# A perceiver block on one core: normalisations wholly on GpSimd, copies of turned rows on ScalarE, one subtraction for the lower parts

## The chip, the cores and the metric

The kernel runs on one core of a Trainium2 chip. The metric is the device time of one execution in microseconds, the median of several runs. The engines are TensorE (PE; its weight loads are PEld), VectorE (DVE), ScalarE (ACT), GpSimd (POOL) and SyncE (SP), which issues most DMAs. Each engine works through its own queue in order; semaphores order the engines among each other.

## The reference, cut to what matters

Four layers of cross attention with a feed-forward part, for a batch of four, then a self attention and a mixture of experts. The inputs are x (4, 128, 128), a context (4, 2048, 128), a side input (4, 128, 2048) and a mask.

```python
x = layernorm(x)
for i in range(4):                                  # layers
    n = norm(x)                                     # (x - mean) / (sqrt(var) + 1e-6)
    q, k, v = n @ Wq[i], ctx @ Wk[i], ctx @ Wv[i]   # 16 heads of 64
    bias = relu(side[..., None] @ Wth[i] + bth[i]) @ Wto[i] + bto[i] + mask   # 32 hidden units
    w = softmax(q @ k.T / 8 + bias)                 # 128 x 2048 for each head
    x = x + (w @ v) @ Wo[i]
    x = x + relu(norm(x) @ Wf1[i] + bf1[i]) @ Wf2[i] + bf2[i]
x = x0 + norm(x)
x = x + self_attention(layernorm(x)); x = x + experts(layernorm(x))
```

## The kernel before, in words

A prologue (to about 140 us) merges weights, turns the context into fp16 parts and builds the first bias. Then 16 steps run, one for each pair of a layer and a batch element (step s is layer s // 4, element s % 4), to about 2014 us. Self attention and experts follow to the end. Step 0 is called FIRST, step 15 LAST, the others MID. The change touches the 16 steps alone.

A step has 16 heads j. For each head the following is done. TensorE makes the scores of 128 rows against 2048 context positions in two halves (L381). VectorE, in negative_maximum (L637, L638), adds the bias to a half, writes it to probs[:, j % 2] and keeps the running maximum; negmax joins the halves (L674). ScalarE takes the exponential in place (L556). GpSimd casts the result to fp16 (upper_of, L284), then subtracts this upper part from the fp32 values to get a lower fp16 part (lower_of, L293), in two halves of 1024 columns with one semaphore each, lower_first and lower_part. SyncE turns the upper and the lower part by a DMA transpose (turn, L237). TensorE multiplies the turned parts of two heads with the context (mix, L404), ScalarE evicts the result (mix_t, L552), TensorE projects it (L427), and the pair is added to the row sum: six of the eight pairs by ScalarE (L516) and GpSimd (add_pair, L306; base, L311 and L313), two by VectorE (add_head, L616).

Beside this each head j of step s builds two of the 32 hidden units of the bias of step s + 1: ScalarE makes unit m (unit_of, L503), VectorE adds it into ps_g (add_unit, L600), the first one with the mask in place of ps_g; for odd m a quarter of the columns is added by TensorE (add_quarter, L417). In the order of VectorE a head is: h0 (first half of the maximum), unit 2j, h1 (second half), negmax, unit 2j + 1, small work. In the order of ScalarE it is: unit 2j + 1, small work, unit 2j + 2, for odd j mix_t, exponential of head j. In LAST no units are built.

What order there is between GpSimd and VectorE: probs and part have two buffers, j % 2. h0 of head j waits for lower_first of head j - 2, h1 for lower_part of head j - 2. The cast of head j waits for the exponential, and for the transposes of head j - 2.

Small products share one PSUM bank, ps_m, in slots named by the head in which TensorE issues them. The table SMALL says for each slot which engine empties it, "v" VectorE or "a" ScalarE; semaphores small_out_v and small_out_a count them, and small_count gives the count to wait for. Slot 2 turns the normalised rows x_n of the next step into x_t (L454, copy L645), slots 4, 8, 12 and 0 make the queries from it; slots 6 and 20 turn f_n into f_t (L457, copy L645), slots 10 and 14 (21 and 22 in LAST) are the feed-forward part.

Normalisations: w = 0 is that of the next step's queries, w = 1 that of the feed-forward part. VectorE takes the moments (moments_of, L583 and L586): for w = 0 at head 9, for w = 1 at head 4 after the last head of the step before was added. GpSimd takes the root (root, L299): for w = 0 at the start of head 11, behind the mask's operation (L343, end of head 10); for w = 1 between the cast and the lower part of head 4. VectorE then does the rest (normalise, L574, L576, L578): for w = 0 at head 13 (x_n), for w = 1 at head 5 (f_n); in LAST the final one comes behind slot 19.

Of the kernel before, what the change touches and what calls it, by code (L numbers as in the profile page):

```python
# [13 lines left out]
T = 2048  # L14
# [26 lines left out]


SMALL = {
    FIRST: {0: "v", 2: "v", 4: "v", 5: "a", 7: "a", 8: "v", 9: "a", 11: "a", 12: "v", 13: "a", 15: "a"},
    MID: {0: "v", 1: "v", 2: "v", 3: "v", 4: "v", 5: "a", 6: "v", 7: "a", 8: "v", 9: "a", 10: "a",
          11: "a", 12: "v", 13: "a", 14: "v", 15: "a"},
    LAST: {0: "v", 1: "v", 3: "v", 5: "a", 6: "v", 7: "a", 9: "a", 10: "a", 11: "a", 13: "a", 14: "v",
           15: "a", 17: "v", 19: "v", 20: "v", 21: "a", 22: "v"},
}
QUERY_SLOTS = (4, 8, 12, 0)  # L50
LAST_SLOTS = 23
# [25 lines left out]
def perceiver(nc, a, out):  # L77

    xq, xk, xv, xo = (a["L0_xattn_" + n] for n in ("Wq", "Wk", "Wv", "Wo"))
    score_dram = nc.dram_tensor("score_weights", (L, 128, NH, 128), F32, kind="Internal").ap()  # L80
    value_dram = nc.dram_tensor("value_weights", (L, 128, NH, 128), F32, kind="Internal").ap()
    parts_dram = nc.dram_tensor("ctx_parts", (B, 128, 2, NB, 128), F16, kind="Internal").ap()
    x_dram = a["x"].rearrange("b f d -> f b d")
    ctx_dram = a["ctx_1024"].rearrange("b (k p) d -> b p k d", p=128)
    side_dram = a["fside_BxSxS2_0"]
    mask_dram = a["mask_Bx1x1xS2_ff0"].rearrange("b o n t -> (b o n) t")

    with ExitStack() as top:
        def sem(name):
            return top.enter_context(nc.semaphore(name))  # L90

        def sbuf(ctx, name, shape, dtype=F32):
            return ctx.enter_context(nc.sbuf_tensor(name, shape, dtype))

        def psum(ctx, name, shape):
            return ctx.enter_context(nc.psum_tensor(name, shape, F32))

        x_all = sbuf(top, "x_all", [128, B, D])
        ident = sbuf(top, "ident", [128, 128])
        ones = sbuf(top, "ones", [128, 128])  # L100
        half = sbuf(top, "half", [128, 3])
        stats = sbuf(top, "stats", [128, B, 6])
        moments = sbuf(top, "moments", [128, B, 2])
        dev = sbuf(top, "dev", [128, B])
        rdev = sbuf(top, "rdev", [128, B])

        with ExitStack() as mem:
            cross_attention(nc, a, top, mem, sem, sbuf, psum, locals())
        with ExitStack() as mem:
            self_attention_and_experts(nc, a, out, top, mem, sem, sbuf, psum, locals())  # L110


def cross_attention(nc, a, top, mem, sem, sbuf, psum, g_):
# [60 lines left out]
    max_ready = sem("max_ready")  # L174
    exp_ready = sem("exp_ready")
    upper_part = sem("upper_part")
    lower_first, lower_part = sem("lower_first"), sem("lower_part")
    upper_turned = sem("upper_turned_even"), sem("upper_turned_odd")
    lower_turned = sem("lower_turned_even"), sem("lower_turned_odd")
    side_next = sem("side_next")  # L180
# [6 lines left out]
    xn_ready = sem("xn_ready")  # L187
    fn_ready = sem("fn_ready")
    mom_ready = sem("query_moments"), sem("ffn_moments")
    sd_ready = sem("query_sd"), sem("ffn_sd")  # L190
    dve_step = sem("dve_step")
    w_score_in, w_value_in = sem("w_score_in"), sem("w_value_in")
    ctx_next, ffn_in = sem("ctx_next"), sem("ffn_in")
# [33 lines left out]
    def _(sp):  # L227
        def turn(kind, s, j, lower):

            if lower:  # L230
                sp.wait_ge(lower_first, at(s, NH, j + 1))
                sp.wait_ge(lower_part, at(s, NH, j + 1))
            else:
                if kind != FIRST or j >= 4:
                    sp.wait_ge(mixing, at(s, PAIRS, j // 2 - 1))
                sp.wait_ge(upper_part, at(s, NH, j + 1))
            sp.dma_start_transpose(probs_t[:, (j // 2) % 2, lower, :, j % 2, :], part[:, j % 2, lower, :]).then_inc(  # L237
                (lower_turned if lower else upper_turned)[j % 2], 16)
# [39 lines left out]
    def _(pool):  # L278
# [7 lines left out]
        def lower_of(kind, s, j):  # L286

            pool.wait_ge(upper_part, at(s, NH, j + 1))
            if kind != FIRST or j >= 2:
                pool.wait_ge(lower_turned[j % 2], at(s, 8 * NH, 16 * (j // 2)))  # L290
            for lo, done in ((0, lower_first), (T // 2, lower_part)):
                hi = lo + T // 2
                pool.tensor_tensor(part[:, j % 2, 1, lo:hi], probs[:, j % 2, lo:hi], part[:, j % 2, 0, lo:hi],  # L293
                                   ALU.subtract).then_inc(done, 1)

        def root(w, n):

            pool.wait_ge(mom_ready[w], n)
            pool.tensor_tensor(sd[:, w:w + 1], mom[:, w, 1:2], half[:, 0:1], ALU.pow).then_inc(sd_ready[w], 1)  # L299

        def add_pair(s, p):

# [17 lines left out]
        def body(kind, s, par):  # L320
            if kind == FIRST:
                for n in range(QUARTERS):
                    diagonal(0, n)
                root(0, 1)
            for j in range(NH):
                if j == 11 and s + 1 < STEPS - 1:
                    root(0, s + 2)
                if j == 0 and kind != FIRST:
                    add_pair(s - 1, 5)
                    base(s - 1)  # L330
# [4 lines left out]
                if j in (8, 10, 12, 14):  # L335
                    add_pair(s, (j - 6) // 2)
                upper_of(kind, s, j)
                if j == 4 and kind != FIRST:
                    root(1, s)
                lower_of(kind, s, j)  # L340
                if j == 10 and s + 2 < STEPS:
                    pool.wait_ge(mask_loaded, at(s, 16, 48))
                    pool.tensor_scalar(mask[:, :], mask[:, :], gw(s + 2, 3 * K), Q_UP, ALU.add, ALU.mult).then_inc(mask_ready, 1)  # L343
            if kind == LAST:
                add_pair(s, 5)
                base(s)
                root(1, s + 1)

        steps(body)

# [1 line left out]
    def _(pe):  # L352
# [78 lines left out]
        def queries(kind, s, j, group):  # L431
            if kind == MID and j == 4:
                pe.wait_ge(w_score_in, 16 * ((s + 1) // B))
            if j == 4:

                pe.wait_ge(small_out_v, small_count(kind, s, 2, "v"))
            for i in range(4):
                mm = pe.matmul(ps_m[:, i * 128:(i + 1) * 128], w_score[:, 4 * group + i, :], x_t[:, :],  # L438
                               start=True, stop=True)
# [2 lines left out]
        def small_product(kind, s, j):  # L442
# [15 lines left out]
            elif j in (10, 21):  # L458

                pe.wait_ge(ffn_in, 48 * ((s - 1 + (j == 21)) // B + 1))  # L460
                pe.wait_ge(small_out_v, small_count(kind, s, 6 if j == 10 else 20, "v"))
                for c in range(FC):
                    mm = pe.matmul(ps_m[:, c * 128:(c + 1) * 128], wf1[:, c * 128:(c + 1) * 128], f_t[:, :],
                                   start=True, stop=True)
# [28 lines left out]
    def _(act):  # L493
# [25 lines left out]
        def take(kind, s, j):  # L519
# [42 lines left out]
    def _(dve):  # L562
# [6 lines left out]
        def settle():  # L569

            dve.wait_ge(dve_step, done[0])

        def normalise(w, src, dst, ready):
            chain(dve.tensor_scalar(rs[:, w:w + 1], sd[:, w:w + 1], NORM_EPS, None, ALU.add))  # L574
            settle()
            chain(dve.reciprocal(rs[:, w:w + 1], rs[:, w:w + 1]))  # L576
            settle()
            dve.tensor_scalar(dst[:, :], src, mom[:, w, 0:1], rs[:, w:w + 1],  # L578
                              ALU.subtract, ALU.mult).then_inc(ready, 1)

        def moments_of(w, rows):

# [41 lines left out]
        def negative_maximum(s, par, j, h, lo):  # L624

            if h == 0 and (s or j >= 2):
                dve.wait_ge(lower_first, at(s, NH, j - 1))
            elif s or j >= 2:
                dve.wait_ge(lower_part, at(s, NH, j - 1))
            dve.wait_ge(scored, at(s, 2 * NH, 2 * j + 1 + h))  # L630
            if h == 0 and (s or j):
# [8 lines left out]

        def take(kind, s, j):

            if j in (2, 6, 20):
                dve.wait_ge(small, small_count(kind, s, j))
                dve.tensor_copy((x_t if j == 2 else f_t)[:, :], ps_m[:, 0:128]).then_inc(small_out_v, 1)  # L645
            elif j in (14, 22):
                dve.wait_ge(small, small_count(kind, s, j))
                dve.tensor_tensor(x_all[:, (s + (3 if j == 14 else 0)) % B, :],
                                  ps_m[:, 0:128], x_mid[:, :], ALU.add).then_inc(small_out_v, 1)
# [15 lines left out]
        def body(kind, s, par):  # L665
            more = kind != LAST
            for j in slots(kind):
# [14 lines left out]
                if kind == FIRST and j == 1:  # L682
                    dve.wait_ge(sd_ready[0], 1)
                    normalise(0, x_all[:, 1, :], x_n, xn_ready)
                if j == 13 and s + 1 < STEPS - 1:
                    dve.wait_ge(sd_ready[0], s + 2)
                    normalise(0, x_all[:, (s + 2) % B, :], x_n, xn_ready)
                if kind != FIRST and j == 5:
                    dve.wait_ge(sd_ready[1], s)
                    normalise(1, x_mid[:, :], f_n, fn_ready)  # L690
# [8 lines left out]
                if j == 19:  # L699
                    dve.wait_ge(sd_ready[1], s + 1)  # L700
                    normalise(1, x_mid[:, :], f_n, fn_ready)

        steps(body)

# [1 line left out]
def prologue(nc, a, mem, sem, sbuf, psum, v):  # L706
# [12 lines left out]
    with ExitStack() as tmp:  # L719
# [95 lines left out]
        def _(pool):  # L815
# [5 lines left out]
            pool.wait_ge(consts, 5)  # L821
# [28 lines left out]

        @block.tensor
        def _(pe):
            pe.wait_ge(consts, 6)
# [618 lines left out]
```

## Time and profile before

| what | value |
|---|---|
| time, median of 3 runs | 2198.34 us (2197.49 to 2204.91) |
| profiled execution: its time, its span | 2199.02 us, 2197.2 us |
| PE busy | 1962.5 us (89%) |
| DVE busy | 1938.9 us (88%) |
| ACT busy | 1777.6 us (81%) |
| POOL busy | 1778.8 us (81%) |
| mean granted TensorE clock | 0.964 |

The shares are means over the prologue, the 16 steps and the tail. The time runs from the first to the last instruction; a stage is read by the busy time of the engines in its own window, and by what ended the idle time before an instruction. The steps are regular to some hundredths of a microsecond, so one step read in order of time stands for the others of its kind.

### The profile page before, as it was taken

How to read it: one execution, taken by the hardware profiler on the slowest of the kernel's cores; microseconds unless marked ns; L12 is line 12 of the kernel's file. 1: busy time of each engine (PE TensorE's matmuls, PEld its weight loads, DVE VectorE, ACT ScalarE, POOL GpSimd, SP SyncE). 2: the span in 40 equal slices, each digit the busy share in tenths (PEclk: the TensorE clock that was granted, in tenths of full speed). 3: DMA queues.
4: the chain of work that ended last, by engine and by line, in shares of the span. 5: the costliest groups of instructions: out<-in, count | busy, mean ns of one | idle time of the engine just before them, and what ended most of it. 6: DMA issues, size and time to landing. Idle time of an engine off the chain costs nothing. (4 is left out here: it accounts for less than half of the span.)

```text
span 2197.2 us, 34414 instructions
## 1 busy us (share of the span) xinstructions
PE 1962.5 (89%) x12305; PEld 1295.9 (59%) x12305; DVE 1938.9 (88%) x2911; ACT 1777.6 (81%) x1721; POOL 1778.8 (81%) x1025
## 2 busy tenths in 40 slices
PE   3769899999999999999999999989998999987779
PEld 3745555565656565655655565656565656655567
DVE  6989999999999999999999999999999999842541
ACT  5879888998989898988998898989898889742343
POOL 3438989999999889998999899989899898996200
PEclk8679999999999999999999999999999999998789
DMA  6739898999999989989898989999898989886300
GB/s 209 275 108 172 153 185 165 182 167 196 173 183 182 173 174 162 188 168 185 161 195 159 189 164 182 168 179 185 171 193 161 187 140 175 154 163 116 87 1 6
DMA packets 1100894, 359.03 MB, mean 163 GB/s; under 512 B 1075310, under 2 KB 1087284, under 8 KB 1092404
## 3 DMA queue, kind: packets, MB, share of 16 engines
q1 hardware_dynamic: 1096316, 356.61, 81.9%
q8 instruction: 99, 1.62, 0.3%
q10 hardware_dynamic: 4408, 0.22, 0.1%
q14 instruction: 71, 0.58, 0.1%
HBM read 75.47 MB, written 12.85 MB: 40 GB/s over the span
## 5 line engine op out<-in xcount | busy, mean ns | idle before, releaser
L503 ACT ACTIVATE unit<-side,gw_all 128x2048 f32<-128x2048 f32 x480 | 1003.1, 2090 | 169.1 <-DVE ps_g L600 165.9
L293 POOL TENSOR_TENSOR part<-probs,part 128x1024 f16<-128x1024 f32 x512 | 1111.3, 2192 | 20.7 <-DMA probs_t<-part 1.7
L600 DVE SCALAR_TENSOR_TENSOR ps_g<-unit,gw_all,ps_g 128x1536 f32<-128x1536 f32 x450 | 937.0, 2082 | 0.0
L404 PE MATMUL ps_u<-probs_t,ctx_h 128*128 128x256 f16 x6144 | 759.6, 274 | 47.8 <-DMA probs_t<-part 47.6
L381 PE MATMUL ps_s<-ctx_t,q_t 128*128 128x512 f16 x2976 | 730.2, 382 | 62.7 <-DVE tops L638 60.4
L404 PEld LDWEIGHTS ps_u<-probs_t,ctx_h 128*128 128x128 f16 x6144 | 598.8, 98 | 239.2 <-issue 78.7
L638 DVE CUSTOM_DVE_ANT_0 probs<-ps_s,bias 128x1024 f32<-128x1024 f32 x496 | 605.2, 1220 | 32.8 <-issue 24.7
L284 POOL CAST part<-probs 128x2048 f16<-128x2048 f32 x256 | 484.4, 1892 | 123.0 <-ACT probs L556 119.2
L381 PEld LDWEIGHTS ps_s<-ctx_t,q_t 128*128 128x128 f16 x2976 | 271.6, 98 | 475.2 <-DVE tops L638 179.0
L556 ACT ACTIVATE probs<-probs,negmax 128x2048 f32<-128x2048 f32 x256 | 510.3, 1993 | 39.1 <-DVE negmax L674 38.9
L417 PE MATMUL ps_g<-unit,diag 128*128 128x512 f32 x450 | 232.4, 598 | 10.7 <-DVE ps_g L600 10.7
L427 PE MATMUL ps_m<-w_value,mix_t 128*128 128x128 f32 x512 | 85.2, 290 | 20.9 <-DVE q_t L655 20.4
L990 DVE SCALAR_TENSOR_TENSOR bias_sum<-first_unit,gw_all,bias_sum 128x2048 f32<-128x2048 f32 x30 | 89.1, 2971 | 4.2 <-ACT first_unit L958 3.4
L427 PEld LDWEIGHTS ps_m<-w_value,mix_t 128*128 128x128 f32 x512 | 69.6, 197 | 32.2 <-DVE q_t L655 27.9
L637 DVE MEMSET pace<- 128x1 f32 x512 | 30.2, 59 | 61.7 <-PE ps_s L381 29.6
L552 ACT ACTIVATE mix_t<-ps_u 128x256 f32<-128x256 f32 x128 | 47.0, 367 | 41.4 <-PE ps_u L404 41.4
L417 PEld LDWEIGHTS ps_g<-unit,diag 128*128 128x128 f32 x450 | 68.1, 191 | 18.9 <-issue 16.5
L958 ACT ACTIVATE first_unit<-side,gw_all 128x2048 f32<-128x2048 f32 x32 | 67.0, 2100 | 14.4 <-DVE bias_sum L990 14.4
L1115 POOL TENSOR_TENSOR rdev<-dev,half 128x4 f32<-128x4 f32 x3 | 3.1, 1019 | 82.5 <-DVE dev L1396 77.5
L438 PE MATMUL ps_m<-x_t,w_score 128*128 128x128 f32 x488 | 64.7, 275 | 0.0
L516 ACT ACTIVATE y_part<-ps_m,rsum 128x128 f32<-128x128 f32 x160 | 49.1, 358 | 18.2 <-PE ps_m L427 18.2
L674 DVE TENSOR_SCALAR negmax<-tops 128x1 f32<-128x1 f32 x256 | 54.9, 215 | 9.1
(199 smaller groups left out, 1405.8 us busy)
## 6 DMA issues: line engine op xcount, KB each, us to landing
side<-in_fside_BxSxS SPq DMA_DIRECT2D x16, 1024.0 KB, 7.4
mask<-in_mask_Bx1x1xS_ff SPq DMA_DIRECT2D x16, 1024.0 KB, 6.7
ctx_h<-ctx_parts SPq DMA_DIRECT2D x15, 1024.0 KB, 6.4
probs_t<-part SPq DMA_TRANSPOSE x512, 4.5
ctx_parts<-ctx_h SPq DMA_DIRECT2D x4, 1024.0 KB, 6.6
score_weights<-w_score SPq DMA_DIRECT2D x4, 1024.0 KB, 4.4
value_weights<-w_value SPq DMA_DIRECT2D x4, 1024.0 KB, 4.8
w<-in_L_ffn_w SPq DMA_DIRECT2D x16, 256.0 KB
```

Source lines behind the costliest of these rows:

```text
L284: pool.tensor_copy(part[:, j % 2, 0, :], probs[:, j % 2, :]).then_inc(upper_part, 1)
L293: pool.tensor_tensor(part[:, j % 2, 1, lo:hi], probs[:, j % 2, lo:hi], part[:, j % 2, 0, lo:hi], ALU.subtract).then_inc(done, 1)
L381: mm = pe.matmul(dst[:, c * 512:(c + 1) * 512], q_t[:, q_part, j, :], ctx_t[:, c_part, bcol + lo:bcol + lo + 512], start=(q_part, c_part) ...
L404: mm = pe.matmul(out, ctx_h[:, of % 2, c_part, k, :], probs_t[:, pair % 2, p_part, k, :, :].rearrange("p h f -> p (h f)"), start=k == 0 an ...
L417: pe.matmul(ps_g[:, REST:T], diag[:, j, :], unit[:, m % 2, REST:T], start=False, stop=True, skip_group_check=True).then_inc(quarter_added, 1)
L427: mm = pe.matmul(ps_m[:, i * 128:(i + 1) * 128], mix_t[:, i * 128:(i + 1) * 128], w_value[:, head + i, :], start=True, stop=True)
L503: act.activation(unit[:, m % 2, :], side[:, lo:lo + T], ACT.Relu, scale=gw(to, k), bias=gw(to, K + k)).then_inc(unit_ready, 1)
L556: act.activation(probs[:, j % 2, :], probs[:, j % 2, :], ACT.Exp, scale=-1.0, bias=negmax[:, j % 2:j % 2 + 1], accum_out=sums[:, j:j + 1]) ...
L600: dve.scalar_tensor_tensor(out=bias[:, 1 - par, :] if m == K - 1 else ps_g[:, 0:hi], in0=unit[:, m % 2, 0:hi], scalar=gw(s + 1, 2 * K + m) ...
L638: dve.tensor_tensor_reduce(probs[:, j % 2, lo:lo + T // 2], src[:, 0:T // 2], bias[:, par, lo:lo + T // 2], -1.0 / Q_UP, HIGH, ALU.add, AL ...
L958: act.activation(first_unit[:, k % 2, :], side[:, 0:T], ACT.Relu, scale=gw_all[:, k:k + 1], bias=gw_all[:, K + k:K + k + 1]).then_inc(firs ...
L990: dve.scalar_tensor_tensor(out=bias[:, 0, :] if k == K - 1 else bias_sum[:, :], in0=first_unit[:, k % 2, :], scalar=gw_all[:, 2 * K + k:2 ...
```

## The change

Four things change in the 16 steps. The root becomes norm: GpSimd takes the root, adds epsilon, takes the power -1 and writes the normalised rows, each operation behind a wait on the one before; VectorE's normalise and its waits for sd_ready are gone. For w = 0 the place stays head 11, ahead of its cast; for w = 1 it moves from between cast and lower part of head 4 to behind the lower part of head 4. The copies of slots 2, 6 and 20 move from VectorE's list to ScalarE's. The two halves of lower_of become one operation of 2048 columns with one semaphore, lower_part. h0 of head j waits for lower_part of head j - 2, h1 for nothing of GpSimd.

```diff
 SMALL = {
-    FIRST: {0: "v", 2: "v", 4: "v", 5: "a", 7: "a", 8: "v", 9: "a", 11: "a", 12: "v", 13: "a", 15: "a"},
-    MID: {0: "v", 1: "v", 2: "v", 3: "v", 4: "v", 5: "a", 6: "v", 7: "a", 8: "v", 9: "a", 10: "a",
+    FIRST: {0: "v", 2: "a", 4: "v", 5: "a", 7: "a", 8: "v", 9: "a", 11: "a", 12: "v", 13: "a", 15: "a"},
+    MID: {0: "v", 1: "v", 2: "a", 3: "v", 4: "v", 5: "a", 6: "a", 7: "a", 8: "v", 9: "a", 10: "a",
           11: "a", 12: "v", 13: "a", 14: "v", 15: "a"},
...
         def turn(kind, s, j, lower):
 
             if lower:
-                sp.wait_ge(lower_first, at(s, NH, j + 1))
                 sp.wait_ge(lower_part, at(s, NH, j + 1))
...
             pool.wait_ge(upper_part, at(s, NH, j + 1))
             if kind != FIRST or j >= 2:
                 pool.wait_ge(lower_turned[j % 2], at(s, 8 * NH, 16 * (j // 2)))
-            for lo, done in ((0, lower_first), (T // 2, lower_part)):
-                hi = lo + T // 2
-                pool.tensor_tensor(part[:, j % 2, 1, lo:hi], probs[:, j % 2, lo:hi], part[:, j % 2, 0, lo:hi],
-                                   ALU.subtract).then_inc(done, 1)
-
-        def root(w, n):
+            pool.tensor_tensor(part[:, j % 2, 1, :], probs[:, j % 2, :], part[:, j % 2, 0, :],
+                               ALU.subtract).then_inc(lower_part, 1)
+
+        n_norm = [0]
+
+        def norm(w, n, src, dst, ready):
 
             pool.wait_ge(mom_ready[w], n)
-            pool.tensor_tensor(sd[:, w:w + 1], mom[:, w, 1:2], half[:, 0:1], ALU.pow).then_inc(sd_ready[w], 1)
+            pool.tensor_tensor(sd[:, w:w + 1], mom[:, w, 1:2], half[:, 0:1], ALU.pow).then_inc(norm_step, 1)
+            pool.wait_ge(norm_step, n_norm[0] + 1)
+            pool.tensor_scalar(sd[:, w:w + 1], sd[:, w:w + 1], NORM_EPS, None, ALU.add).then_inc(norm_step, 1)
+            pool.wait_ge(norm_step, n_norm[0] + 2)
+            pool.tensor_tensor(rs[:, w:w + 1], sd[:, w:w + 1], half[:, 3:4], ALU.pow).then_inc(norm_step, 1)
+            pool.wait_ge(norm_step, n_norm[0] + 3)
+            n_norm[0] += 3
+            pool.tensor_scalar(dst[:, :], src, mom[:, w, 0:1], rs[:, w:w + 1], ALU.subtract, ALU.mult).then_inc(ready, 1)
...
             for j in range(NH):
                 if j == 11 and s + 1 < STEPS - 1:
-                    root(0, s + 2)
+                    norm(0, s + 2, x_all[:, (s + 2) % B, :], x_n, xn_ready)
...
                 upper_of(kind, s, j)
+                lower_of(kind, s, j)
+                if j == 0 and kind == FIRST:
+                    norm(0, 1, x_all[:, 1, :], x_n, xn_ready)
                 if j == 4 and kind != FIRST:
-                    root(1, s)
-                lower_of(kind, s, j)
+                    norm(1, s, x_mid[:, :], f_n, fn_ready)
...
+            elif j in (2, 6, 20):
+                act.activation((x_t if j == 2 else f_t)[:, :], ps_m[:, 0:128], ACT.Copy).then_inc(small_out_a, 1)
             else:
                 scaled_pair(kind, s, j)
...
-        def normalise(w, src, dst, ready):
-            chain(dve.tensor_scalar(rs[:, w:w + 1], sd[:, w:w + 1], NORM_EPS, None, ALU.add))
-            settle()
-            chain(dve.reciprocal(rs[:, w:w + 1], rs[:, w:w + 1]))
-            settle()
-            dve.tensor_scalar(dst[:, :], src, mom[:, w, 0:1], rs[:, w:w + 1],
-                              ALU.subtract, ALU.mult).then_inc(ready, 1)
...
         def negative_maximum(s, par, j, h, lo):
 
             if h == 0 and (s or j >= 2):
-                dve.wait_ge(lower_first, at(s, NH, j - 1))
-            elif s or j >= 2:
                 dve.wait_ge(lower_part, at(s, NH, j - 1))
```

## Rows read from the trace of the kernel before

**Rows 1.** Busy us in steps 4 and 15: window, length; PE, PEld, DVE, ACT, POOL.

```profile
612.10:728.10 116.00, 109.28 (x693) 69.38 (x690) 114.03 (x173) 104.99 (x94) 107.00 (x58) 1.00 0.92 182
...
1902.30:2014.30 112.00, 96.28 (x671) 66.83 (x669) 48.45 (x131) 42.86 (x60) 109.28 (x62) 0.98 0.90 163
```

**Rows 2.** Timeline of step 4, heads 5 to 9 (start us, us, engine, line, operation).

```profile
648.40 1.23 DVE L638 CUSTOM_DVE_ANT_0 probs<-ps_s,bias 128x1024 f32<-128x1024 f32 x1
...
656.25 1.22 DVE L638 CUSTOM_DVE_ANT_0 probs<-ps_s,bias 128x1024 f32<-128x1024 f32 x1
...
657.40 2.35 DVE L600 SCALAR_TENSOR_TENSOR ps_g<-unit,gw_all,ps_g 128x2048 f32<-128x2048 f32 x1
...
662.79 1.22 DVE L638 CUSTOM_DVE_ANT_0 probs<-ps_s,bias 128x1024 f32<-128x1024 f32 x1
...
665.97 4.24 POOL L293 TENSOR_TENSOR part<-probs,part 128x1024 f16<-128x1024 f32 x2
...
669.53 1.22 DVE L638 CUSTOM_DVE_ANT_0 probs<-ps_s,bias 128x1024 f32<-128x1024 f32 x1
...
672.77 4.25 POOL L293 TENSOR_TENSOR part<-probs,part 128x1024 f16<-128x1024 f32 x2
...
676.07 1.22 DVE L638 CUSTOM_DVE_ANT_0 probs<-ps_s,bias 128x1024 f32<-128x1024 f32 x1
```

**Rows 3.** Timeline of step 4, VectorE behind the units of head 5.

```profile
654.93 0.15 DVE L574 TENSOR_SCALAR rs<-sd 128x1 f32<-128x1 f32 x1
...
655.58 0.17 DVE L695 RECIPROCAL rsum<-sums 128x4 f32<-128x4 f32 x1
```

**Rows 4.** Timeline of step 4, heads 11 to 13, GpSimd and VectorE.

```profile
697.59 2.00 POOL L343 TENSOR_SCALAR mask<-mask,gw_all 128x2048 f32<-128x2048 f32 x1
...
700.04 1.91 POOL L284 CAST part<-probs 128x2048 f16<-128x2048 f32 x1
...
702.03 2.14 POOL L293 TENSOR_TENSOR part<-probs,part 128x1024 f16<-128x1024 f32 x1
...
704.21 1.22 DVE L638 CUSTOM_DVE_ANT_0 probs<-ps_s,bias 128x1024 f32<-128x1024 f32 x1 [0.56 <-issue]
...
710.73 0.15 DVE L574 TENSOR_SCALAR rs<-sd 128x1 f32<-128x1 f32 x1
...
713.10 0.17 DVE L695 RECIPROCAL rsum<-sums 128x4 f32<-128x4 f32 x1
```

**Rows 5.** Groups by line, costliest first (count, busy us, mean ns, idle before).

```profile
L516 ACT ACTIVATE y_part<-ps_m,rsum 128x128 f32<-128x128 f32 x160 | 49.1, 358 | 18.2 <-PE ps_m L427 18.2
...
L838 POOL TENSOR_TENSOR ctx_h<-ctx_n,ctx_h 128x2048 f16<-128x2048 f32 x4 | 24.0, 6008 | 0.3
...
L578 DVE TENSOR_SCALAR x_n<-x_all,mom,rs 128x128 f32<-128x128 f32 x15 | 24.0, 1600 | 0.5
...
L317 POOL TENSOR_TENSOR diag<-ident,gw_all 128x128 f32<-128x128 f32 x60 | 23.6, 403 | 31.2 <-POOLq L719 31.2
...
L299 POOL TENSOR_TENSOR sd<-mom,half 128x1 f32<-128x1 f32 x31 | 17.1, 553 | 19.4 <-DVE mom L586 19.4
```

**Rows 6.** Timeline of step 4, head 0: VectorE and GpSimd.

```profile
613.29 3.14 DVE L600 SCALAR_TENSOR_TENSOR ps_g<-unit,gw_all,mask 128x2048 f32<-128x2048 f32 x1
...
614.36 6.17 POOL L293 TENSOR_TENSOR part<-probs,part 128x1024 f16<-128x1024 f32 x2
...
624.22 4.24 POOL L293 TENSOR_TENSOR part<-probs,part 128x1024 f16<-128x1024 f32 x2
...
626.68 1.22 DVE L638 CUSTOM_DVE_ANT_0 probs<-ps_s,bias 128x1024 f32<-128x1024 f32 x1
```

**Rows 7.** Timeline of step 5, TensorE at head 3.

```profile
758.92 2.72 PE L404 MATMUL ps_u<-probs_t,ctx_h 128*128 128x256 f16 x12 [2.83 <-DMA probs_t<-part]
```

**Rows 8.** Waits (engine and line, waited for, us in total, times, longest).

```profile
PE ps_u L404 <- DMA probs_t<-part: 47.6, 35, 7.1
...
DVE pace L637 <- POOL part L293: 2.0, 2, 1.1
```

More of the change, by code:

```diff
@@ L43 @@
 SMALL = {
-    FIRST: {0: "v", 2: "v", 4: "v", 5: "a", 7: "a", 8: "v", 9: "a", 11: "a", 12: "v", 13: "a", 15: "a"},
-    MID: {0: "v", 1: "v", 2: "v", 3: "v", 4: "v", 5: "a", 6: "v", 7: "a", 8: "v", 9: "a", 10: "a",
+    FIRST: {0: "v", 2: "a", 4: "v", 5: "a", 7: "a", 8: "v", 9: "a", 11: "a", 12: "v", 13: "a", 15: "a"},
+    MID: {0: "v", 1: "v", 2: "a", 3: "v", 4: "v", 5: "a", 6: "a", 7: "a", 8: "v", 9: "a", 10: "a",
           11: "a", 12: "v", 13: "a", 14: "v", 15: "a"},
-    LAST: {0: "v", 1: "v", 3: "v", 5: "a", 6: "v", 7: "a", 9: "a", 10: "a", 11: "a", 13: "a", 14: "v",
-           15: "a", 17: "v", 19: "v", 20: "v", 21: "a", 22: "v"},
+    LAST: {0: "v", 1: "v", 3: "v", 5: "a", 6: "a", 7: "a", 9: "a", 10: "a", 11: "a", 13: "a", 14: "v",
+           15: "a", 17: "v", 19: "v", 20: "a", 21: "a", 22: "v"},
 }
@@ L100, in perceiver @@
         ones = sbuf(top, "ones", [128, 128])
-        half = sbuf(top, "half", [128, 3])
+        half = sbuf(top, "half", [128, 4])
         stats = sbuf(top, "stats", [128, B, 6])
@@ L176, in cross_attention @@
     upper_part = sem("upper_part")
-    lower_first, lower_part = sem("lower_first"), sem("lower_part")
+    lower_part = sem("lower_part")
     upper_turned = sem("upper_turned_even"), sem("upper_turned_odd")
@@ L189, in cross_attention @@
     mom_ready = sem("query_moments"), sem("ffn_moments")
-    sd_ready = sem("query_sd"), sem("ffn_sd")
+    norm_step = sem("norm_step")
     dve_step = sem("dve_step")
@@ L323, in body @@
                     diagonal(0, n)
-                root(0, 1)
             for j in range(NH):
                 if j == 11 and s + 1 < STEPS - 1:
-                    root(0, s + 2)
+                    norm(0, s + 2, x_all[:, (s + 2) % B, :], x_n, xn_ready)
                 if j == 0 and kind != FIRST:
@@ L346, in body @@
                 base(s)
-                root(1, s + 1)
+                norm(1, s + 1, x_mid[:, :], f_n, fn_ready)
         steps(body)
@@ L434, in queries @@
             if j == 4:
-                pe.wait_ge(small_out_v, small_count(kind, s, 2, "v"))
+                pe.wait_ge(small_out_a, small_count(kind, s, 2, "a"))
             for i in range(4):
@@ L460, in small_product @@
                 pe.wait_ge(ffn_in, 48 * ((s - 1 + (j == 21)) // B + 1))
-                pe.wait_ge(small_out_v, small_count(kind, s, 6 if j == 10 else 20, "v"))
+                pe.wait_ge(small_out_a, small_count(kind, s, 6 if j == 10 else 20, "a"))
                 for c in range(FC):
@@ L641, in take @@
         def take(kind, s, j):
[L643 to L646, printed above, removed]
+            if j in (14, 22):
                 dve.wait_ge(small, small_count(kind, s, j))
@@ L681, in body @@
                     moments_of(0, x_all[:, (s + 2) % B, :])
[L682 to L690, printed above, removed]
                 if j % 4 == 1 and j in SMALL[kind] and j < 20:
@@ L698, in body @@
                         take(kind2, s2, j2)
-                if j == 19:
-                    dve.wait_ge(sd_ready[1], s + 1)
-                    normalise(1, x_mid[:, :], f_n, fn_ready)
         steps(body)
@@ L820, in _ @@
             pool.memset(half[:, 2:3], Q_UP).then_inc(consts, 1)
-            pool.wait_ge(consts, 5)
+            pool.memset(half[:, 3:4], -1.0).then_inc(consts, 1)
+            pool.wait_ge(consts, 6)
             pool.affine_select(out=ident[:, :], in_=ident[:, :], compare_op=ALU.not_equal, fill=1.0, base=0,
@@ L852, in _ @@
         def _(pe):
-            pe.wait_ge(consts, 6)
+            pe.wait_ge(consts, 7)
             for n, (what, i, w, c) in enumerate(fills):
```

## The prediction, made before the changed kernel was run

> **What bounds the kernel now.** I read first the busy time by stage, then the order of work of step 4, then the price of each operation that is moved. Names: h0(j) is the first half of VectorE's maximum of head j (L638, it writes probs), exp(j) ScalarE's exponential (L556), cast(j) and lower(j) GpSimd's two operations on that head (L284, L293); lower(j) is two halves now.
>
> Step 4 takes 116.0 us, in which VectorE is busy 114.0, GpSimd 107.0, ScalarE 105.0 [rows 1]: VectorE has 2 us to spare, GpSimd 9. Step 15 is different: no units are added, and GpSimd is busy 109.3 of 112.0. So the steps 0 to 14 go by VectorE's pace, step 15 by GpSimd's.
>
> But VectorE also waits for GpSimd, by a hair. h0(j+2) overwrites the buffer of probs that lower(j) reads. Today it waits for the first half only. In [rows 2] h0(8) starts at 669.53 while lower(6) runs from 665.97 to 670.21: VectorE begins 0.68 us before the second half has ended. This overlap is what the change takes away. The loop from one h0 to the h0 two heads on: h0(6) starts at 656.25 and lower(6) ends at 670.21, 13.96 later. For odd heads ScalarE evicts the mix ahead of exp(j), and the loop is longer: h0(7) at 662.79, the end of lower(7) at 677.02, 14.23. Without small work in between VectorE does a head in 6.54 (h0(8) to h0(9)), two in 13.1: less than the loop.
>
> **The change, part by part.**
>
> *Off VectorE.* At head 5 epsilon, reciprocal and f_n go: 654.93 to 655.58, 0.65 us [rows 3]. At head 13 the same for x_n: 710.73 to 713.10, 2.37 us [rows 4], because x_n takes 2.05 there instead of 0.35. By the sum of [rows 5], 24.0 us for 15, eleven of them are long and four short; in the order of time the short ones are the first and those of steps 2, 6 and 10. The two copies are worth about 0.21 each (h0(7) to h0(8) takes 6.74, h0(8) to h0(9) 6.54 [rows 2]). That is 3.4 us in a step with a long x_n, and some 44 us in all (11 x 2.37 + 4 x 0.65 + 14 x 0.65 + 29 x 0.21) if nothing else moved.
>
> *One subtraction for two.* A half takes 2.14 [rows 4], the pair 4.24 [rows 2]. The whole size stands in the prologue: 128x2048, 6.01 us [rows 5], as I read it with the same delay in front as lower(15), which takes 6.17 where a pair takes 4.24, so 1.93 more [rows 6]. 6.01 - 1.93 = 4.08, and I take that: 0.16 saved per head. Bounds: 4.24 (nothing saved) and 3.84 (the start-up saved is no more than a whole operation of 128 columns, 0.40 [rows 5]). Its price is the wait: h0(j+2) now waits for all of lower(j). The maximum's instruction stands at the head of VectorE's queue; behind it are the additions of units, for which ScalarE waits, and the next half of the scores on TensorE. The new loop is 13.96 - 0.16 + 0.04 (from the end of the first half of lower(11), 704.17, to h0(13), 704.21 [rows 4]) = 13.84 for even heads, 14.11 for odd ones.
>
> *Onto GpSimd.* Each normalisation keeps its root (0.55 [rows 5]) and gains an addition on one column (0 to the 0.55 of the root, which is one column too; 0.25 taken, the middle), a second power (0.55), the operation on 128 columns (0.12, a sixteenth of the mask's 2.00 on 2048 [rows 4], to the 0.40 of two inputs; 0.30 taken, nearer to the latter, which is as wide), and three waits on itself of 0.08 (cast(11) ends 701.95, lower(11) starts 702.03 [rows 4]): 1.35, between 0.9 and 1.75. For x_n it stands ahead of cast(11), right behind the mask; for f_n behind lower(4), where GpSimd idles in front of cast(5) anyway (its 9 spare us of [rows 1]), so nothing.
>
> *Onto ScalarE.* Two copies of 128 columns a step, 0.36 each by [rows 5], ahead of an addition's unit. ScalarE has 11 us to spare in a step [rows 1]; I cost them at nothing. Without that cover 30 copies would cost 11 us.
>
> Now step 4, in three places.
> (a) Head 0. lower(15) is 1.93 late, then come add_pair, base and cast(0); lower(0) runs from 624.22 to 628.46, and h0(2) started at 626.68 [rows 6]. With both subtractions 0.16 shorter lower(0) ends at 628.14 and h0(2) starts at 628.18: +1.5; 0.1 of it comes back by head 4. **+1.4.**
> (b) Heads 5 to 9. From h0(5), 648.40, to h0(9), 676.07, are 27.67 [rows 2]; two odd loops take 28.22. The 0.65 and 0.21 that VectorE saves here go into the wait. **+0.55.**
> (c) Heads 11 to 14. Mask, root and cast lead to lower(11) at 702.03, and h0(13) already waits for its first half. Now it starts at 702.03 - 0.16 + 1.35 = 703.22 and ends at 707.30; h0(13) moves from 704.21 to 707.34, +3.1. The 2.37 of x_n come back behind it, and one more odd loop costs 0.35. **+1.1.**
> Together +3.05 for steps 4, 8 and 12: 9.2. Steps 2, 6 and 10 have a short x_n, so 0.65 comes back and not 2.37: 4.8 each, 14.3. In the seven odd steps TensorE stands at head 3 for transposes that queue behind the step's loads (in step 5 it starts the mix at 758.92 after 2.83 idle and is held again [rows 7]; 47.6 us in all [rows 8]); those depend on lower(0) and lower(1), which end no later than now, so (a) vanishes in that stall: 1.65 each, 11.6. Step 14 has no x_n on either side: (a), (b), and up to 2.1 for the second half of a lower(11) behind the mask, 4.1. Step 0 lacks (a), and its norm of x_n delays cast(1) by some 0.8: 2.4. Sum +41.6. Step 15 goes by GpSimd, 16 x 0.16 = -2.5. The last normalisation of f_n lies on the path: 0.25 + 0.55 + 0.30 for 0.65, with the slower copy +0.6. In all +39.7: from 2199.0 (span 2197.2 plus 1.8 around it) to 2238.7. The median of the runs shown is 0.7 below the profiled one, so **2238**.
>
> **The rivals.**
> *A, no change (0.15): the wait moves into stalls that are there anyway.* As (a) does in the odd steps, (b) and (c) could vanish in stalls on transposes and scores; a kernel with later lower parts would also lose part of the 47.6 us of [rows 8]. If 34 of these went, the time would be 2205. Against it: in step 4 VectorE is busy 114.0 of 116.0, so there is hardly a stall to hide in.
> *B, faster (0.10): the single subtraction is much cheaper than two halves.* Each us off it takes away 8 loops x 14 steps and 16 heads of step 15, 128 us, so it decides at 4.08 - 39.7/128 = 3.77. At 3.4 the loops (13.2 and 13.4) are about VectorE's own pace: (a) is +0.7, (b) -0.9, (c) 0; with steps 2, 6, 10 at +1.5, the odd ones at -0.9 and 13 us off step 15 about 2183. Against it: 128 columns take 0.40 in all [rows 5], so no half holds 0.47 us of start-up.
> *C, slower still (0.07): a lock.* The first addition of a step reads unit and mask; it took 3.14 where its likes take 2.35 and lower(15) behind it 1.93 longer [rows 2, 6]: the two exclude each other. Now VectorE comes first, behind cast(15). If h0(0) comes some 0.8 us later against cast(15), lower(15) comes first, and the addition waits up to 4.08: 14 x (4.08 - 0.79) less the 14 x 1.93 that GpSimd no longer loses, +19, 2257.
> The Trainium skill (SBUF — State Buffer, "SBUF: two separate sides") has it as a rule: GpSimd and a VectorE operation with two SBUF inputs share a pair of ports as a lock, held for the whole instruction by the one that starts first. By that rule one long instruction locks for twice as long as a half; the trace agrees so far as the 3.14 and 6.17 go, and C is what it would give.
>
> **How the numbers follow.** The forecast has 0.68. Its own bounds: 0.24 less or 0.16 more for the subtraction (112 loops: -27, +18), the normalisation between 0.9 and 1.75 (15 times: -7, +6), half of the copies in the open (+6): 2204 to 2268. This range reaches down past A's 2205 and holds C's 2257. Left out are B and the nearer half of A. Runs tell a change from none at about 0.5%, 2187 to 2209: faster 0.10, same 0.14, slower 0.76.
>
> **What would show it.** Right: lower parts of about 4.08; idle time of VectorE in front of L637 put down to the lower part, some 5 to 7 us a step, against 2.0 in all now [rows 8]; VectorE's busy time down by about 3 us a step while the step grows; two heads from h0 to h0 never under 13.8; 2 to 3 us in front of head 13. Wrong: a subtraction under 3.77; odd steps that grow as much as even ones (then (a) isn't absorbed); a normalisation that takes over 2 us on GpSimd, or idle time of VectorE in front of the units, which would point to the copies.

## The result, and the profile after

The changed kernel takes 2247.02 us (median of 4 runs, 2242.86 to 2249.38) against 2198.57 before: a ratio of 1.0212, 95% interval 1.0188 to 1.0237. The forecast was 2238 in a range of 2204 to 2268. The profiled execution has a span of 2244.9 us, 47.7 more than before. All 47.7 lie between h0(0) of step 0 and h0(0) of step 15; from there to the end it is 295.0 us against 294.9.

Busy time by engine, the first part of the page after the change:

```profile
PE 1979.6 (88%) x12305; PEld 1299.1 (58%) x12305; DVE 1897.5 (85%) x2787; ACT 1783.2 (79%) x1752; POOL 1793.4 (80%) x863
```

VectorE works 41 us less (1938.9 before), ScalarE 6 and GpSimd 15 more, and the kernel is slower. Step 4 alone (window, length, then busy us of PE, PEld, DVE, ACT and POOL, granted clock, DMA share, GB/s):

```profile
624.84:745.20 120.36, 110.73 (x692) 69.85 (x690) 111.30 (x163) 105.32 (x95) 107.90 (x48) 0.99 0.89 175
```

Against step 4 in [rows 1] it is 4.4 us longer, with VectorE busy 2.7 less: VectorE, which had 2 us to spare, now stands idle for 9. What it waits for stands in the view of waits (engine, line, waited for: us in total, times, longest):

```profile
ACT unit L510 <- DVE ps_g L601: 224.2, 196, 4.2
DVE probs L637 <- issue: 160.3, 121, 4.9
...
PE ps_s L388 <- DVE tops L637: 137.8, 169, 3.6
...
PE ps_u L411 <- DMA probs_t<-part: 20.4, 13, 6.8
```

The profile names no releaser for the second row ("issue"). The order of time does: in 149 of the 254 later heads h0(j) starts within 0.1 us of the end of lower(j-2), in 134 of them 0.04 us after it (5 within 0.1 us before the change). So the row is the wait for the lower part; it read 25.5 us before. ScalarE's wait for units rises with it (165.9 before) and TensorE's for the maxima (60.4), while TensorE's wait for transposes falls from the 47.6 of [rows 8].

The groups by line (count, busy us, mean ns, idle before) with the new prices; L290 and L305 answer to [rows 2, 5]:

```profile
L290 POOL TENSOR_TENSOR part<-probs,part 128x2048 f16<-128x2048 f32 x256 | 1074.0, 4195 | 20.6
...
L298 POOL TENSOR_TENSOR sd<-mom,half 128x1 f32<-128x1 f32 x31 | 17.7, 570 | 14.1 <-DVE mom L587 14.1
L302 POOL TENSOR_TENSOR rs<-sd,half 128x1 f32<-128x1 f32 x31 | 17.5, 564 | 2.6
...
L305 POOL TENSOR_SCALAR x_n<-x_all,mom,rs 128x128 f32<-128x128 f32 x15 | 12.0, 802 | 1.6
...
L300 POOL TENSOR_SCALAR sd<-sd 128x1 f32<-128x1 f32 x31 | 7.1, 230 | 2.9
```

Step 4, heads 11 to 14, the place of [rows 4] (start us, us, engine, line; in brackets the idle time before and its releaser):

```profile
712.46 1.97 POOL L350 TENSOR_SCALAR mask<-mask,gw_all 128x2048 f32<-128x2048 f32 x1
...
714.39 0.57 POOL L298 TENSOR_TENSOR sd<-mom,half 128x1 f32<-128x1 f32 x1
715.06 0.23 POOL L300 TENSOR_SCALAR sd<-sd 128x1 f32<-128x1 f32 x1
...
715.38 0.56 POOL L302 TENSOR_TENSOR rs<-sd,half 128x1 f32<-128x1 f32 x1
...
716.04 0.80 POOL L305 TENSOR_SCALAR x_n<-x_all,mom,rs 128x128 f32<-128x128 f32 x1
716.79 1.89 POOL L283 CAST part<-probs 128x2048 f16<-128x2048 f32 x1
...
718.77 4.08 POOL L290 TENSOR_TENSOR part<-probs,part 128x2048 f16<-128x2048 f32 x1
...
722.89 1.22 DVE L637 CUSTOM_DVE_ANT_0 probs<-ps_s,bias 128x1024 f32<-128x1024 f32 x1 [3.74 <-issue]
...
724.17 2.74 PE L388 MATMUL ps_s<-ctx_t,q_t 128*128 128x512 f16 x6 [3.23 <-DVE tops L637]
...
726.71 1.84 PE L411 MATMUL ps_u<-probs_t,ctx_h 128*128 128x256 f16 x12
726.96 1.22 DVE L637 CUSTOM_DVE_ANT_0 probs<-ps_s,bias 128x1024 f32<-128x1024 f32 x1 [0.57 <-issue]
```

From 714.39 to 716.79 the norm holds GpSimd for 2.40 us, where the root alone held it for 0.55. lower(11) ends at 722.85 and h0(13) starts at 722.89, after 3.74 us of VectorE's idle time. TensorE has stood still for 3.23 us by then, and its next six score matmuls take 2.74 us where six take 1.47 elsewhere.

The 2.74 us have their reason in the granted clock. Three of the 14 places behind that idle time, the same view as of step 4 above:

```profile
724.17:727.17 3.00, 3.00 (x9) 1.22 (x10) 2.43 (x3) 0.75 (x1) 2.92 (x2) 0.50 0.91 170
...
1087.23:1090.23 3.00, 3.00 (x19) 1.98 (x20) 3.00 (x3) 0.76 (x1) 2.92 (x2) 1.00 0.91 169
1207.23:1210.23 3.00, 3.00 (x19) 1.98 (x20) 3.00 (x3) 0.75 (x1) 2.92 (x2) 1.00 0.91 170
```

In the first TensorE was granted half its speed (1.2 of 2.4 GHz) and began 9 matmuls in 3 us, in the others 19 at full speed. Of the 14 steps with a norm of x_n, each with 3.2 to 3.6 us of idle time in this place, 11 show a drop (0.50 to 0.66) and 3 none.

### The profile page after: what moved, and what is told of

Same layout as the page of the kernel before. It is cut to its first block and busy times, and to the rows that moved or that the text cites. A ratio compares the mean times of both kernels' runs of the same rounds, so it can differ in the third digit from the quotient of the medians.

```text
span 2244.9 us, 33649 instructions
## 1 busy us (share of the span) xinstructions
PE 1979.6 (88%) x12305; PEld 1299.1 (58%) x12305; DVE 1897.5 (85%) x2787; ACT 1783.2 (79%) x1752; POOL 1793.4 (80%) x863
## 5 line engine op out<-in xcount | busy, mean ns | idle before, releaser
L290 POOL TENSOR_TENSOR part<-probs,part 128x2048 f16<-128x2048 f32 x256 | 1074.0, 4195 | 20.6
L388 PE MATMUL ps_s<-ctx_t,q_t 128*128 128x512 f16 x2976 | 739.5, 385 | 139.6 <-DVE tops L637 137.8
L424 PEld LDWEIGHTS ps_g<-unit,diag 128*128 128x128 f32 x450 | 69.1, 194 | 18.4 <-issue 15.8
L445 PEld LDWEIGHTS ps_m<-x_t,w_score 128*128 128x128 f32 x488 | 59.3, 192 | 1.4
L312 POOL TENSOR_TENSOR y_acc<-y_acc,y_part 128x256 f32<-128x256 f32 x80 | 58.4, 730 | 0.0
```

Source lines behind the costliest of these rows:

```text
L290: pool.tensor_tensor(part[:, j % 2, 1, :], probs[:, j % 2, :], part[:, j % 2, 0, :], ALU.subtract).then_inc(lower_part, 1)
L388: mm = pe.matmul(dst[:, c * 512:(c + 1) * 512], q_t[:, q_part, j, :], ctx_t[:, c_part, bcol + lo:bcol + lo + 512], start=(q_part, c_part) ...
L424: pe.matmul(ps_g[:, REST:T], diag[:, j, :], unit[:, m % 2, REST:T], start=False, stop=True, skip_group_check=True).then_inc(quarter_added, 1)
```

## The experiments

All ran beside the kernel before. Ratios are to it, with their 95% intervals; its median was 2200.5 to 2203.1 us beside these runs and 2198.57 beside the changed kernel, so where a time and a ratio differ, the ratio counts.

### Is it the wait?

**e1_halves**: the changed kernel with its subtraction in two halves again.

```diff
-pool.tensor_tensor(part[..., :], probs[..., :], part[..., :], ALU.subtract).then_inc(lower_part, 1)
+for lo, done in ((0, lower_first), (T // 2, lower_part)): ...   # h0 waits for lower_first
```

> The changed kernel with the lower part in two halves again, h0 waiting for the first half alone; normalisations and copies stay moved. Theory (the wait for the whole subtraction costs the time): the loops from h0 to h0 two heads on fall below VectorE's own pace again, and what is left is 3.4 us a step off VectorE against some 2.4 us of normalisation ahead of cast(11): about 2188 us, between 2180 and 2199. Rival N (the normalisations on GpSimd cost it, 2.4 us each): the time stays within 10 us of the changed kernel's 2247. Rival S (the copies on ScalarE): the same, over 2235.

Measured 2202.66 us, 1.0006 [0.9990, 1.0021]. The slowdown is gone, so the one subtraction is needed for it. But nothing is gained from VectorE's lighter load, which I had expected.

**e9_halves_full_wait**: the same two halves, but h0 waits for the second.

```diff
-dve.wait_ge(lower_first, at(s, NH, j - 1))
+dve.wait_ge(lower_part, at(s, NH, j - 1))
```

> The changed kernel with its subtraction cut in two halves again, but h0 waits for the second half, not the first. The price on GpSimd is two instructions of about 2.05 instead of one of 4.08 (0.04 to 0.05 more a head), the wait is the changed kernel's. Theory (it is the wait, not the form of the instruction): as slow as the changed kernel or a little slower, 2246 to 2260. Rival (the single long instruction itself slows others, by the port it holds for 4.08 us at a stretch): 2203 to 2225.

Measured 2272.88 us, 1.0319 [1.0296, 1.0342], beyond my upper end. Its wait and its two halves (group by line, 512 of them):

```profile
DVE probs L640 <- issue: 191.4, 157, 5.2
```

```profile
L293 POOL TENSOR_TENSOR part<-probs,part 128x1024 f16<-128x1024 f32 x512 | 1110.1, 2189 | 20.6
```

Only the wait of h0 differs from e1_halves (h1, which follows it, needs none of its own then), and that is 70 us. It is the wait and not the form of the instruction: the single instruction, 36 us cheaper in all (1110.1 against 1074.0), even wins back 26 us (2272.9 against 2247.0). Part of these 26 us is the clock: the place behind the idle time shows a drop in all 14 steps here (0.50 to 0.69), in 11 of the changed kernel. In e1_halves the same row of waits reads 58.4 us, 28 times.

**e2_merge_only**: the kernel before with the one subtraction and its wait, and nothing else.

> The kernel before with nothing changed but the one subtraction and its one semaphore. Theory: two heads take 13.8 to 14.1 us at least and the wait at head 2, at heads 7 to 9 and at head 13 comes without any time given back by VectorE: about 2242 us. Rivals N and S: 0.16 us saved for each head that GpSimd paces, 2195 to 2199.

Measured 2217.24 us, 1.0076 [1.0053, 1.0098]: neither the theory's 2242 nor no change. The subtraction with its wait, alone, is a third of the loss. One reason that it isn't more stands in the group of VectorE's x_n:

```profile
L575 DVE TENSOR_SCALAR x_n<-x_all,mom,rs 128x128 f32<-128x128 f32 x15 | 5.8, 385 | 0.5
```

Fifteen take 5.8 us, where the kernel before needs 24.0 [rows 5]: h0(13) comes later, and x_n no longer meets GpSimd's subtraction. From h0(11) to the next step's h0(0) step 8 takes 37.9 us in both kernels. The Trainium skill (SBUF — State Buffer, "SBUF: two separate sides") says of such an operation that in its fast two-port modes it and GpSimd take a shared pair of ports in turn, and the later one is blocked for the whole of the other; 1600 ns against 385 on the mean agrees.

The other reasons: the seven odd steps do not grow at all (3.8 us shorter together), and from h0(0) of step 15 on the kernel takes 3.3 us less (291.6 against 294.9).

### Which part is the rest?

**e7_merge_copies**: the changed kernel with its norms back on VectorE.

> The changed kernel without its moved normalisations: one subtraction, copies on ScalarE, norms on VectorE as before. Theory (costs add up: the merged subtraction alone +19, the copies nothing): 2212 to 2222, so that the norms are the other 25 to 35 us of the changed kernel. Rival (the copies cost under the merged subtraction, where ScalarE's exponentials are on the chain exp, cast, subtraction, h0): 2226 to 2236.

**e6_norm_only**: the kernel before with the two norms on GpSimd, halves and VectorE's copies kept.

> The kernel before with the two normalisations alone moved to GpSimd, at the changed kernel's places (x_n's ahead of the cast of head 11, f_n's after the subtraction of head 4); the subtraction stays in two halves, the copies stay on VectorE. Theory (the wait for the whole subtraction is what makes GpSimd's time count; without it GpSimd has slack): the norms cost nothing here, 2194 to 2206. Rival (the halves kernel came out at 2203 because norms that cost and copies that gain cancelled): 2210 to 2220 here, and the copies alone then come out at 2180 to 2192.

**e8_copies_only**: the kernel before with the copies of x_t and f_t on ScalarE.

> The kernel before with the copies of x_t and f_t on ScalarE and nothing else. Theory (both engines have room around heads 4, 8, 10): no change, 2194 to 2204. Rival (VectorE's freed time is worth something, and the norms ate it in the halves kernel): 2180 to 2192. Second rival (the copy waits on ScalarE behind exponentials of 3.5 us each, and TensorE's next slot waits for it): 2206 to 2216.

| kernel | subtraction | norms | copies | us | ratio |
|---|---|---|---|---|---|
| before | halves | VectorE | VectorE | 2198.57 | 1 |
| e8_copies_only | halves | VectorE | ScalarE | 2202.88 | 0.9996 [0.9979, 1.0013] |
| e6_norm_only | halves | GpSimd | VectorE | 2204.78 | 1.0011 [0.9995, 1.0028] |
| e1_halves | halves | GpSimd | ScalarE | 2202.66 | 1.0006 [0.9990, 1.0021] |
| e2_merge_only | one | VectorE | VectorE | 2217.24 | 1.0076 [1.0053, 1.0098] |
| e7_merge_copies | one | VectorE | ScalarE | 2213.55 | 1.0056 [1.0038, 1.0074] |
| changed | one | GpSimd | ScalarE | 2247.02 | 1.0212 [1.0188, 1.0237] |

The copies cost nothing in either row. The norms cost nothing measurable beside halves, and some 33 us beside the one subtraction (2247.0 against 2213.6): the two parts of the change are not additive. GpSimd's time counts only where VectorE waits for all of it.

### What makes a norm so dear?

**e4_norm_late**: the changed kernel with x_n's norm at the start of head 14.

```diff
-if j == 11 and s + 1 < STEPS - 1:
+if j == 14 and s + 1 < STEPS - 1:
     norm(0, s + 2, x_all[:, (s + 2) % B, :], x_n, xn_ready)
```

> The changed kernel with x_n's normalisation moved from the start of head 11, right behind the mask, to the start of head 14, where GpSimd stood idle for 1.56 us. Theory: the 3 us wait in front of h0(13) shrinks to under 1 us, some 1 us comes back as a delay of cast(14): 15 to 20 us less than the changed kernel, about 2229. If only the subtraction's wait counts and the place of the normalisation does not: within 4 us of 2247.

Measured 2223.05 us, 1.0100 [1.0076, 1.0124]: 24 of the 33 us are x_n's place behind the mask and ahead of cast(11), the drops of the clock that follow there included. The wait does not vanish, it moves: the next step's h0(0) now waits for lower(14) (VectorE idle for 1.77 us at the end of step 4), TensorE stands still there for 2.3 to 2.6 us, and 9 of 14 steps have a drop behind it (0.50 to 0.71).

**e10_norm_shorter** and **e11_norm_longer**: the norm with one power, and with its rows written twice.

```diff
-sd = var ** 0.5;  sd = sd + NORM_EPS;  rs = sd ** -1.0      # three instructions of GpSimd
+rs = var ** -0.5                                            # e10: one, without the epsilon
...
+pool.tensor_scalar(dst[:, :], src, mom[:, w, 0:1], rs[:, w:w + 1], ALU.subtract, ALU.mult)   # e11: once more
```

> The changed kernel with a shorter normalisation: one power of -1/2 in place of power 1/2, addition of the epsilon and power -1 (the epsilon is left out). By the changed kernel's rows (0.57, 0.23, 0.56 us and 0.08 between each) that is 0.95 us less in each of the two norms. Theory (a third to a half of x_n's price is TensorE's clock: in 11 of 14 steps of the changed kernel TensorE idles 3.2 to 3.6 us ahead of head 13's second half and comes back at a granted 0.50 to 0.66): the idle time shrinks to some 2.3 us, the drops are gone (13 us), and 0.95 us less at head 13 and at head 5 give 6 to 16 more: 2218 to 2229. Rival (each us of the norm counts for itself, no clock): 2232 to 2240.

> The changed kernel with the normalised rows written twice, so each norm is about 0.88 us longer on GpSimd. Theory: TensorE's idle time ahead of head 13's second half grows to some 4.1 us, the granted clock drops behind it in all 14 steps instead of 11, and the norm's own length counts once at head 13 and half at heads 5 to 9: 2259 to 2272. Rival (GpSimd's slack takes most of it up at head 14): 2249 to 2256.

Measured 2223.03 us, 1.0093 [1.0069, 1.0118], and 2274.86, 1.0329 [1.0308, 1.0350]. 0.95 us off a norm is worth 24 us, 0.88 us on it cost 28 (by the ratios both are 26): 24 is 1.7 us a step, more than the norm lost. Step 4 of e10_norm_shorter, the counterpart of the rows at 722.89 and 724.17:

```profile
716.23 1.22 DVE L633 CUSTOM_DVE_ANT_0 probs<-ps_s,bias 128x1024 f32<-128x1024 f32 x1 [2.79 <-issue]
...
717.51 1.47 PE L384 MATMUL ps_s<-ctx_t,q_t 128*128 128x512 f16 x6 [2.27 <-DVE tops L633]
```

and two of its windows behind that idle time:

```profile
717.51:720.51 3.00, 3.00 (x19) 1.97 (x20) 3.00 (x3) 0.75 (x1) 2.92 (x2) 1.00 0.90 169
...
1433.23:1436.23 3.00, 3.00 (x9) 1.22 (x10) 2.43 (x3) 0.76 (x1) 2.92 (x2) 0.50 0.91 169
```

The idle time is 2.25 to 2.64 now, as expected, but the drops are not all gone: 7 of 14 steps still have one, 11 in the changed kernel, all 14 in e11_norm_longer (0.50 to 0.71, after 4.1 to 4.5 us). Sorting the steps by what they were granted separates the two causes. From the starts of h0 in the order of time, us behind h0(11), all odd steps and steps 4, 8 and 12 (the others have a shorter stretch at the mask):

| kernel | h0(13) | next h0(0), granted 1.00 | next h0(0), after a drop | steps with a drop |
|---|---|---|---|---|
| e7_merge_copies | 15.8 | 37.9 to 38.2 | | none |
| e10_norm_shorter | 16.7 | 38.2 to 38.5 | 39.0 to 39.5 | 7 of 14 |
| changed | 17.7 | 39.15 (two steps) | 39.9 to 41.2 | 11 of 14 |
| e11_norm_longer | 18.6 | | 41.0 to 42.2 | 14 of 14 |

Down the second column h0(13) moves by 0.9 us for each 0.9 of norm. At a granted 1.00 the first 0.9 costs 0.3 at the end of the step, since head 13 leaves some room, and the next costs a full 1.0. A drop costs 0.7 to 2.1 on top. In the changed kernel x_n's norm thus costs 14 x 1.28 (39.15 less 37.87) = 18 us of waiting, and the drops add 12.5 (ten steps against 39.15, or 39.49 for steps like 2; step 0, which has no counterpart, left out). With 3.3 us behind the start of step 15 (295.0 against 291.7) that is 33.8; the two spans differ by 32.7.

### Why is VectorE's freed time worth nothing?

**e5_halves_late**: e1_halves with x_n's norm at head 14.

> Both: halves again and x_n's normalisation at head 14. Theory: VectorE's pace for most heads, 2180 to 2188 us, no slower than the halves alone. If the place of the normalisation doesn't matter once h0 waits for the first half only: the same as the halves alone within 3 us.

Measured 2200.95 us, 1.0000 [0.9984, 1.0016]: the expected gain isn't there. The waits of e1_halves show where the time of its lighter VectorE goes:

```profile
PE ps_u L414 <- DMA probs_t<-part: 59.0, 44, 7.1
DVE probs L642 <- issue: 58.4, 28, 4.2
...
DVE pace L641 <- PE ps_s L391: 40.2, 56, 4.3
```

Before, these rows read 47.6, 25.5 and 29.6. In its profiled execution the steps 0 to 14 take 1756.0 us instead of 1757.8, and from step 15 on it takes 300.5 instead of 294.9; where those 5.6 us come from stays open. I tried the first row.

**e12_weights_later**: the kernel before with the feed-forward weights of steps 1, 5, 9 and 13 loaded behind head 3's upper transpose.

```diff
-            if kind != FIRST and (s - 1) % B == 0:      # ahead of head 0's transposes
+                if j == 3 and kind != FIRST and (s - 1) % B == 0:      # behind turn(kind, s, 3, 0)
                     ...  # wf1, wf2, bf2 as before
```

> The kernel before with the feed-forward weights of steps 1, 5, 9 and 13 loaded behind the transposes of head 3 instead of ahead of head 0's. Theory (in those steps TensorE waits for the turned probabilities of heads 0 to 2, up to 2.8 us at a time, because the load of 0.5 MB runs ahead of them beside the 1 MB of the next units' input; those steps take 119 to 120 us, the plain ones 115): 2182 to 2192. Rival (the stall moves to heads 4 to 6 with the load, or these steps are longer for something else): 2194 to 2204.

Measured 2184.56 us, 0.9917 [0.9896, 0.9939]: faster than both kernels. Steps 1, 5, 9 and 13 take 117.8, 116.3, 116.0 and 116.0 us instead of 120.0, 120.4, 119.4 and 119.1, which is 12.8 of the 17.0 us between the two spans; step 11, 3.8 shorter too, varies as much where no load was moved (121.7 before, 117.5 in e8_copies_only). The stall of [rows 7] is gone; TensorE's mixes of heads 3 and 4 there, the first 28.0 us behind the step's h0(0) instead of 30.8 and with no idle time put down to a DMA:

```profile
753.67 1.47 PE L404 MATMUL ps_u<-probs_t,ctx_h 128*128 128x256 f16 x12
...
756.72 1.47 PE L404 MATMUL ps_u<-probs_t,ctx_h 128*128 128x256 f16 x12
```

**e13_all_later**: e5_halves_late with the same weights later.

> Norms on GpSimd with x_n's at the start of head 14, copies on ScalarE, the subtraction in two halves, and the feed-forward weights loaded behind head 3. Theory (VectorE's freed 45 us came to nothing in the halves kernels because TensorE waited for the DMA transposes, 59 us there against 48 before): faster than the kernel before with the weights later alone, 2172 to 2184. Rival (the freed time is worth nothing, TensorE's own work and its order bound both): the same as that kernel within 5 us.

Measured 2187.12 us, 0.9923 [0.9897, 0.9948], the same as e12_weights_later. The expected gain isn't there. That does not clear the transposes, because TensorE waits longer for them again than the 37.1 us of e12_weights_later. Two rows of its waits:

```profile
PE ps_u L414 <- DMA probs_t<-part: 58.2, 50, 7.1
DVE probs L642 <- issue: 50.1, 47, 5.0
```

With less work on VectorE it waits twice as long for the first half of lower(j-2) as in e12_weights_later (25.8): the work went to the engine that VectorE waits for. Where this costs most stands in the steps. Steps 2, 6 and 10, in which GpSimd also makes fifteen diagonals (L317 in [rows 5]), take 9.3 us more than in e12_weights_later, and the other twelve 5.3 less. Step 6 in e12_weights_later and in e13_all_later, the same view as of step 4 above:

```profile
841.91:956.80 114.89, 109.10 (x692) 69.38 (x690) 112.31 (x173) 104.83 (x94) 110.89 (x72) 1.00 0.94 174
...
837.96:955.83 117.87, 109.14 (x692) 69.20 (x690) 111.19 (x164) 106.47 (x95) 114.83 (x79) 1.00 0.94 170
```

VectorE works 1.1 us less, GpSimd 3.9 more, and GpSimd, with 3 us to spare, is now the busiest engine. By the profiled executions the norms do this and not the copies: against the kernel before, the same three steps are 1.4, 4.2 and 4.3 us longer in e6_norm_only and 0.2 shorter in e8_copies_only. That GpSimd takes the gain in the other steps too is argued from the waits, and no run shows it. A third buffer of probs, which would take the wait itself away, was not tried.

## Why the prediction was right or wrong

**Right: the wait.** It was said to take VectorE's slack and to set the pace. e1_halves and e9_halves_full_wait show it: 2203 without it, 2273 with it, the same instructions otherwise.

**Right: the price of the subtraction.** 4.08 was taken. 242 of the 256 take 4.06 to 4.11; the 14 at the steps' beginnings take 6.01 or 6.02, behind VectorE's first addition, as before. Rivals B (3.77) and C (the addition that waits instead) are out. The loops of two heads were forecast at 13.84 and 14.11; the shortest in steps 1 to 14 are 13.84 for even heads and 14.11 for odd ones.

**Wrong: the norm on GpSimd.** "The operation on 128 columns (... 0.30 taken ...)" takes 0.80, twice its upper bound of 0.40, and the price over the root is 1.85 (2.40 less 0.55) instead of 1.35, above the bound of 1.75. The bounds were a sixteenth of the mask's 2.00 and a two-input operation of the same width. Neither row has two column operands as this one has.

**Half right: (c), heads 11 to 14.** Forecast +1.1. At full clock it is +1.2 (39.15 against 37.92), the larger norm being nearly covered by room at head 13 that the step did not count. What it left out was TensorE: idle for 3.2 us, it came back at half clock in 11 of 14 steps. Step 4 pays +2.1, and 12.5 us of the 47.7 are this. No part of the sum, and no rival, had it.

**A little low: (a) and (b).** (a) was +1.4 and is 1.45 in step 4, by the start of h0(4). (b) was +0.55 and is 0.9, from h0(5) to h0(9). So steps 4, 8 and 12 grew by 14.0 in all (forecast 9.2), steps 2, 6 and 10 by 18.9 (14.3). That the latter suffer more because they have no long x_n to lose is borne out: under the subtraction alone with the copies, from h0(11) on, e7_merge_copies loses 1.5 us in steps 2, 6 and 10 and nothing in step 4 (forecast of the difference: 1.7).

**Right, and too cautious: the odd steps.** They were to swallow (a) in the stall on transposes: seven grew by 8.5 us together (forecast 11.6), the six even ones from 2 to 12 by 33.0. The wait on transposes fell by 27 us. e12_weights_later shows for four of them that it is the loads ahead of the transposes. So rival A came true, but in the odd steps alone.

**Right: f_n and the copies at nothing, in steps 1 to 14.** Up to h0(11) the changed kernel and e7_merge_copies differ by 0.4 us in the sum over fifteen steps. The cover was just used up: with 0.88 us more of norm, h0(7) of step 4 is 0.9 later.

**Wrong: step 15.** "-2.5" stood for 16 cheaper subtractions, and f_n's norm at head 4 was costed at nothing by the 9 spare us of step 4. But step 15 goes by GpSimd, as the prediction itself says. lower(15) ends 3.7 us earlier under e2_merge_only, and only 1.7 under the change. The tail after it grew by 1.8, not 0.6.

The sum: forecast 39.7, profiled 47.7 (steps 4, 8, 12 +4.8; 2, 6, 10 +4.6; odd -3.1; steps 0 and 14 -0.3; step 15 and tail +2.0, together +8.0). Without the drops' 12.5 us it would have been too high by 4.5. Two misses on opposite sides brought it this near: that it lies 9 us off and not further is in part luck.

Of the signs that were named beforehand, VectorE's waits are larger than said (10 us a step for 5 to 7, and 3.74 ahead of head 13 for 2 to 3), and the norm took over 2 us, which had been listed as a sign that the price is wrong.

## What to carry to other kernels

Work moved to an engine with some per cent of idle time is free only so long as nobody waits for the end of that engine's queue: beside a wait on half a tile the norms cost nothing, beside a wait on the whole tile 33 us. Where a chain already has a wait of 2 us, ask what stands idle behind it: a longer stall of TensorE can be paid a second time in the clock that it comes back at, as in 11 of 14 steps here. A stall that hides part of a loss, like the odd steps' here, is itself the better thing to change: moving one load of 0.5 MB behind a few transposes gained 0.8%, more than any version of this change.

## What the runs showed of the hardware

- On GpSimd an operation on 128x128 with two column operands takes 0.80 us (31 of them), one on 128x2048 with one column operand and a constant 1.97. A power on a single column takes 0.57, an addition on one 0.23.
- TensorE's granted clock behind an idle time of nearly one length differed from step to step: 1.00 three times and 0.50 to 0.66 eleven times after 3.2 to 3.6 us, 1.00 seven times and 0.50 to 0.72 seven times after 2.25 to 2.64 (e10_norm_shorter). What decides it within one kernel stays open.
